# Strips of scores among the first projections, with the first layer norm in pairs, a sign chain on another engine and another load order

## The edit

In group 0 the eight strips of tile 7 take places in the ring between the projections, two behind each of the blocks 2 to 5. The first layer norm computes variance and deviation for two tiles at once on GpSimd, and tiles 0 to 3 are normalized by VectorE, tiles 4 to 7 by ScalarE. The chain that gives the two gates their sign and least size moves from VectorE to GpSimd, with six instructions in place of five. The codes of the first block are loaded ahead of the last two of four pieces of modulation weights. TensorE waits for the high part of a block's first weights, and for the low part only ahead of the first product that reads it. The scheduler's costs, arrival times and preferences have other values; the four tables are left out below.

```diff
@@ -71,13 +71,18 @@
 
 def ring_items():
 
-    items = [(0, "project", j, KT * c) for j in range(PROJ) for c in range(2)]
+    items = []
+    for j in range(PROJ):
+        items += [(0, "project", j, KT * c) for c in range(2)]
+        if j >= 2:
+            items += [(0, "scores", ORDER[0], u) for u in range(2 * (j - 2), 2 * (j - 1))]
     for n in range(NKV):
         strips = [(n, "scores", t, u) for t, u in HEADS]
         parts = [(n + 1, "project", j, u) for j in range(PROJ) for u in range(2 * KT)] if n < NKV - 1 else []
         among = parts[:2 * KT * AHEAD]
         for i, item in enumerate(strips):
-            items.append(item)
+            if n or i >= 2 * REP:
+                items.append(item)
             k = (len(strips) - ALONE, i + 1 - ALONE)
             while among and len(among) * k[0] > 2 * KT * AHEAD * (k[0] - k[1]):
                 items.append(among.pop(0))
...
@@ -210,10 +215,21 @@
     for i, t in enumerate(tiles):
         work.add("dve", 0.68, "stats", t, n, ready(t), arrival(i))
         work.add("dve", 0.15, "aggregate", t, n, [("stats", t, n, 0)])
-        work.add(*(("dve", 0.3) if n else ("pool", 0.45)), "variance", t, n, [("aggregate", t, n, 0)])
-        work.add("pool", 0.65, "deviation", t, n, [("variance", t, n, 0)])
-        work.add("act", 0.2, "shift", t, n, [("deviation", t, n, 0)])
-        work.add("act", 0.6, "normed", t, n, [("shift", t, n, 0)] + [("turn", 5, 5, 0)] * n)
+        if n:
+            work.add("dve", 0.3, "variance", t, n, [("aggregate", t, n, 0)])
+            work.add("pool", 0.65, "deviation", t, n, [("variance", t, n, 0)])
+            work.add("act", 0.33, "shift", t, n, [("deviation", t, n, 0)])
+            work.add("act", 0.72, "normed", t, n, [("shift", t, n, 0), ("turn", 5, 5, 0)])
+        elif i % 2:
+            work.add("pool", 0.28, "variance", t // 2, n, [("aggregate", t, n, 0)])
+            work.add("pool", 0.75, "deviation", t // 2, n, [("variance", t // 2, n, 0)])
+            if t >= ST // 2:
+                work.add("dve", 0.17, "shift", t // 2, n, [("deviation", t // 2, n, 0)])
+            for j in (t - 1, t):
+                if t < ST // 2:
+                    work.add("dve", 0.48, "normed", j, n, [("deviation", t // 2, n, 0)])
+                else:
+                    work.add("act", 0.75, "normed", j, n, [("shift", t // 2, n, 0)])
...
-X_ARRIVAL, MOD_ARRIVAL = (6.4, 7.9, 9.4, 10.9), 12.2
-CODES_ARRIVAL, ROPE_ARRIVAL, CONSTANTS = (17.2, 18.4, 22.2, 23.4, 24.6, 26.0), 21.0, 27.0
+X_ARRIVAL, MOD_ARRIVAL = (5.5, 6.9, 8.4, 9.9), (10.8, 12.1, 14.9, 16.2)
+CODES_ARRIVAL, ROPE_ARRIVAL, CONSTANTS = (14.0, 18.4, 22.2, 23.4, 24.6, 26.0), 21.0, 27.0
...
-    table.add("dve", 2.2, "gate_sign", 0, 0, [("columns", 2, KT - 1, 0)])
+    table.add("pool", 3.2, "gate_sign", 0, 0, [("columns", 2, KT - 1, 0)])
...
-NEAR, LATE, SETTLE = 0.45, 0.085, 26.4
-PREFERENCE, LEAD = 3.4, 31.9
+NEAR, LATE, SETTLE = 0.45, 0.085, 38.1
+PREFERENCE, LEAD = 5.7, 16.5
...
@@ -889,8 +924,9 @@
             for i in range(ST // 2):
                 x_pair(i)
             for c in range(KT):
+                if c == KT // 2:
+                    first_codes(0)
                 mod_piece(0, c)
-            first_codes(0)
             first_codes(1)
             sp.dma_start(cos_s[:, :], cos_t).then_inc(rope_loaded, 16)
             sp.dma_start(sin_s[:, :], sin_t).then_inc(rope_loaded, 16)
@@ -947,16 +983,41 @@
 
...
+            def variance(i):
+
+                t = 2 * i
+                pool.wait_ge(ln_stats, ln(t + 1, 0))
+                pool.tensor_scalar(stats[:, pair(t), 2], stats[:, pair(t), 1], EPS, 1.0, ALU.add, ALU.mult).then_inc(ln_var, 1)
+                if t >= ST // 2:
+                    pool.tensor_scalar(stats[:, pair(t), 4], stats[:, pair(t), 0], -1.0, 1.0, ALU.mult, ALU.mult).then_inc(ln_var, 1)
 
             def deviation(t, n):
 
-                pool.wait_ge(ln_var, 2 * ln(t, n))
-                pool.tensor_tensor(stats[:, t, 3:4], stats[:, t, 2:3], small[:, 24:25], ALU.pow).then_inc(ln_rstd, 1)
...
+                    pool.tensor_tensor(stats[:, pair(2 * t), 3], stats[:, pair(2 * t), 2], small[:, 24:25].to_broadcast([P, 2]),
+                                       ALU.pow).then_inc(ln_rstd, 1)
+
+            def gate_sign():
+
+                gate_, sign, size = mod_col[:, 4:6, :].rearrange("p v c -> p (v c)"), small[:, 48:56], small[:, 56:64]
+                pool.wait_ge(mod_cols_done, columns_of(2, KT - 1))
+                pool.tensor_scalar(sign, gate_, 0.0, 2.0, ALU.is_ge, ALU.mult).then_inc(gate_chain, 1)
+                pool.wait_ge(gate_chain, 1)
+                pool.tensor_scalar(sign, sign, -1.0, 1.0, ALU.add, ALU.mult).then_inc(gate_chain, 1)
+                pool.wait_ge(gate_chain, 2)
+                pool.tensor_tensor(size, gate_, sign, ALU.mult).then_inc(gate_chain, 1)
+                pool.wait_ge(gate_chain, 3)
+                pool.tensor_scalar(size, size, 0.25, 1.0, ALU.max, ALU.mult).then_inc(gate_chain, 1)
+                pool.wait_ge(gate_chain, 4)
+                pool.tensor_tensor(gate_, size, sign, ALU.mult).then_inc(gate_chain, 1)
+                pool.wait_ge(gate_chain, 5)
+                pool.wait_ge(scale_o_loaded, 16)
+                pool.tensor_tensor(scale_o[:, :, :], scale_o[:, :, :],
+                                   mod_col[:, 4, :].unsqueeze(2).to_broadcast([P, KT, NKV * REP]), ALU.mult).then_inc(gate_chain, 1)
...
+            def shift(i):
+
+                t = 2 * i
+                dve.wait_ge(ln_rstd, deviations_of(i, 0))
+                dve.wait_ge(ln_var, vars_of(i, 0))
+                dve.tensor_tensor(stats[:, pair(t), 5], stats[:, pair(t), 4], stats[:, pair(t), 3], ALU.mult).then_inc(ln_shift, 1)
+
+            def normed(t):
+
+                dve.wait_ge(ln_rstd, deviations_of(t // 2, 0))
+                dve.tensor_scalar(x_in[:, t, :], x_in[:, t, :], stats[:, t, 0:1], stats[:, t, 3:4],
+                                  ALU.subtract, ALU.mult).then_inc(ln_normed_a, 1)
...
-            def gate_sign():
-
-                gate_, sign, size = mod_col[:, 4:6, :].rearrange("p v c -> p (v c)"), small[:, 48:56], small[:, 56:64]
-                dve.wait_ge(mod_cols_done, columns_of(2, KT - 1))
-                gate_link(dve.tensor_scalar(sign, gate_, 0.0, 2.0, ALU.is_ge, ALU.mult))
-                gate_link(dve.tensor_scalar(sign, sign, -1.0, None, ALU.add))
-                gate_link(dve.tensor_tensor(size, gate_, sign, ALU.mult))
-                gate_link(dve.scalar_tensor_tensor(gate_, size, 0.25, sign, ALU.max, ALU.mult))
-                dve.wait_ge(scale_o_loaded, 16)
-                gate_link(dve.tensor_tensor(scale_o[:, :, :], scale_o[:, :, :],
-                                            mod_col[:, 4, :].unsqueeze(2).to_broadcast([P, KT, NKV * REP]), ALU.mult))
...
-                    pe.wait_ge(*((w_first_lo_a, j + 1) if low_on_pool(j) else (w_first_lo_b, j - 1)))
+                    pe.wait_ge(w_first_hi, j + 1)
                 if j == 0:
                     pe.wait_ge((x_lo_done, h_lo_done)[c], kt + 1)
-                mm = product(project_at(0, j, KT * c), (w_hi[:, kt, j * HD:(j + 1) * HD], w_first_lo[kt // 2][:, kt % 2, j * HD:(j + 1) * HD]),
-                             (h_hi[:, kt, c * CH:(c + 1) * CH], h_lo[:, kt, c * CH:(c + 1) * CH]), kt == 0, kt == KT - 1)
+                dst, cols, tokens_ = project_at(0, j, KT * c), slice(j * HD, (j + 1) * HD), slice(c * CH, (c + 1) * CH)
+                pe.matmul(dst, w_hi[:, kt, cols], h_hi[:, kt, tokens_], start=kt == 0, stop=False)
+                pe.matmul(dst, w_hi[:, kt, cols], h_lo[:, kt, tokens_], start=False, stop=False)
+                if kt == 0:
+                    pe.wait_ge(*((w_first_lo_a, j + 1) if low_on_pool(j) else (w_first_lo_b, j - 1)))
+                mm = pe.matmul(dst, w_first_lo[kt // 2][:, kt % 2, cols], h_hi[:, kt, tokens_], start=False, stop=kt == KT - 1)
...
```

More of the change, by code:

```diff
@@ L286, in program_tasks @@
     for c in range(KT):
-        table.add("dve", 1.9, "columns", 0, c, [("silu_copy", 0, 0, 0)], MOD_ARRIVAL + 1.3 * c)
+        table.add("dve", 1.6, "columns", 0, c, [("silu_copy", 0, 0, 0)], MOD_ARRIVAL[c])
         table.add("dve", 1.5, "columns", 2, c, [("silu_rows", 1, 0, 0), ("columns", 0, c, 0)], 28.0 + 1.3 * c)
@@ L294, in program_tasks @@
             table.add("dve", 0.68, "w_scaled", j, part, [("w_low", 0, 0, 0)] * (j == PROJ - 1), CODES_ARRIVAL[j])
-        table.add("act", 0.54, "w_high", j, 0, [("w_scaled", j, 1, 0)])
-        table.add(*(("pool", 1.1) if low_on_pool(j) else ("dve", 1.3)), "w_low", j, 0, [("w_high", j, 0, 0)])
+        table.add("act", 0.6, "w_high", j, 0, [("w_scaled", j, 1, 0)])
+        table.add(*(("pool", 1.8) if low_on_pool(j) else ("dve", 1.3)), "w_low", j, 0, [("w_high", j, 0, 0)])
     more(0, table)
@@ L446 @@
-TILE_FAVOUR = {"acc_turn/0": 4.1, "acc_turn/3": -3.6, "acc_turn/4": 10.8, "acc_turn/5": -9.3, "acc_turn/6": -17.7,
[9 rows of a table removed]
```

(80 more changed lines are left out.)

## The computation

```python
mod = (_silu(L0_c) @ L0_wmod).reshape(L0_c.shape[0], 6, 1, -1)
sa, ca, ga, sb, cb, gb = (mod[:, 0], mod[:, 1], mod[:, 2], mod[:, 3], mod[:, 4], mod[:, 5])
ga = (2 * (ga >= 0) - 1) * jnp.maximum(jnp.abs(ga), 0.25)
gb = (2 * (gb >= 0) - 1) * jnp.maximum(jnp.abs(gb), 0.25)
h = _layernorm(x, axis=-1) * (1 + ca) + sa
x = x + ga * _L0_attn_ref(h, ...)
h = _layernorm(x, axis=-1) * (1 + cb) + sb
x = x + gb * _L0_ffn_ref(h, ...)
# in the attention
w = (qw.astype(jnp.float32) - ZERO) * jnp.repeat(scales, GS, axis=0)
q = _apply_rope(q, cos, sin)
k = _apply_rope(k, cos, sin)
scores = jnp.einsum('bhqd,bhkd->bhqk', q, k) / math.sqrt(HD)
scores = jnp.where(causal[None, None], scores, jnp.finfo(scores.dtype).min)
attn = jax.nn.softmax(scores.astype(jnp.float32), axis=-1).astype(q.dtype)
ctx = jnp.einsum('bhqk,bhkd->bhqd', attn, v)
```

## Baseline

| what | value |
|---|---|
| time, median of 3 runs | 964.18 us (963.58 to 965.98) |
| time of the profiled execution | 963.85 us |
| its span in the trace | 962.1 us |
| TensorE busy (share of the span) | 929.6 us (97%) |
| VectorE busy | 873.0 us (91%) |
| ScalarE busy | 750.7 us (78%) |
| GpSimd busy | 763.7 us (79%) |
| chain of waits, by engine | TensorE 72%, GpSimd 11%, VectorE 8%, issue 5%, ScalarE 3% |

### Profiler output for the unedited kernel

One profiled execution on the slowest core, in us unless ns is written; L12 is line 12 of the kernel. 1 busy time (PEld: TensorE's weight loads), 2 busy tenths in 40 slices (PEclk: granted clock), 3 DMA queues, 4 the chain that ended last, 5 costly groups with the idle time before them and its releaser, 6 DMA issues.

```text
span 962.1 us, 17693 instructions
## 1 busy us (share of the span) xinstructions
PE 929.6 (97%) x5406; PEld 801.0 (83%) x5406; DVE 873.0 (91%) x2147; ACT 750.7 (78%) x1577; POOL 763.7 (79%) x745
## 2 busy tenths in 40 slices
PE   4988999999999999999999999999999999999998
PEld 3766888898888988898888988898888988997776
DVE  5997999999989999899989999999998999888874
ACT  6667898788977887788887897788878887788641
POOL 4877789767996889868996889878996799667830
PEclk9999999999999999999999999999999999999999
DMA  9331100101010010101010010101010002011002
GB/s 323 123 124 52 56 1 1 56 1 39 18 35 23 22 34 18 39 2 50 7 40 18 23 35 18 39 12 45 1 45 13 23 1 67 16 62 57 25 8 81
DMA packets 20879, 39.73 MB, mean 41 GB/s; under 512 B 3241, under 2 KB 6705, under 8 KB 20785
## 3 DMA queue, kind: packets, MB, share of 16 engines
q1 hardware_dynamic: 20784, 38.60, 12.5%
HBM read 36.50 MB, written 2.10 MB: 40 GB/s over the span
## 4 chain that ended last, share of the span: by engine, by line
PE 72%; POOL 11%; DVE 8%; issue 5%; ACT 3%; DMA 0%; POOLq 0%; SPq 0%; DVEq 0%; ACTq 0%
PE ring L1780 14%; PE bank L1816 10%; PE bank L1694 6%; PE bank L1696 6%; PE bank L1695 6%; PE ring L1800 5%; PE ring L1801 5%; PE ring L1802 5%; PE bank L1839 4%; PE bank L1840 4%; POOL acc L1063 3%; POOL prob L1070 3%; POOL w_hi L1042 1%; DVE proj_f L1479 1%; POOL proj_f L1029 1%
## 5 line engine op out<-in xcount | busy, mean ns | idle before, releaser
L1070 POOL TENSOR_SCALAR prob<-prob,inv_sum 128x1024 f32<-128x1024 f32 (+7 forms) x256 | 192.5, 760 | 98.0 <-DVE inv_sum L1504 95.8
L1251 ACT ACTIVATE prob<-prob,neg_max 128x1024 f32<-128x1024 f32 (+7 forms) x256 | 198.1, 778 | 60.3 <-DVE neg_max L1545 58.2
L1552 DVE TENSOR_TENSOR pt_lo<-bank,pt_hi 128x512 fp32r<-128x512 f32 x288 | 196.7, 683 | 19.2 <-ACT pt_hi L1123 18.5
L1123 ACT ACTIVATE pt_hi<-bank 128x512 fp32r<-128x512 f32 x288 | 171.7, 598 | 38.7 <-PE bank L1696 32.7
L1816 PE MATMUL bank<-ident,prob 128*128 128x128 f32 x1152 | 171.8, 273 | 3.0 <-DVE pt_lo L1552 2.4
L1816 PEld LDWEIGHTS bank<-ident,prob 128*128 128x128 f32 x1152 | 140.0, 140 | 31.7 <-DVE pt_lo L1552 5.6
L1780 PE MATMUL ring<-h_hi,w_hi 128*128 128x512 f32 x336 | 138.6, 412 | 2.6 <-POOL w_hi L1042 1.4
L1800 PE MATMUL ring<-k_hi,q_hi 128*128 128x512 f32 (+5 forms) x384 | 137.2, 357 | 4.0 <-DVE neg_max L1545 3.7
L1545 DVE CUSTOM_DVE_ANT_0 prob<-ring,mask 128x512 f32<-128x512 f32 (+5 forms) x256 | 135.2, 530 | 3.4 <-PE ring L1802 3.0
L1839 PE MATMUL bank<-ctx_hi,wo_codes 128*128 128x256 f32 x512 | 133.9, 288 | 3.5 <-ACT part_b L1285 3.0
L1780 PE MATMUL ring<-h_lo,w_hi 128*128 128x512 f32 x336 | 132.3, 394 | 0.0
(11 more groups left out here) (207 smaller groups left out, 2177.5 us busy)
## 6 DMA issues: line engine op xcount, KB each, us to landing
w_int<-in_qkv_w SPq DMA_DIRECT2D x28, 384.0 KB, 3.0
w_int<-in_o_w SPq DMA_DIRECT2D x32, 256.0 KB, 2.6
acc<-in_mod_t SPq DMA_DIRECT2D x12, 512.0 KB, 6.5
prob<-in_hid SPq DMA_DIRECT2D x4, 512.0 KB, 5.1
out_x<-acc SPq DMA_DIRECT2D x8, 256.0 KB, 2.0
prob<-in_first_s SPq DMA_DIRECT2D x5, 256.0 KB, 9.0
cos_s<-in_hid SPq DMA_DIRECT2D x4, 256.0 KB, 3.9
sin_s<-in_hid SPq DMA_DIRECT2D x4, 256.0 KB, 3.1
```

The lines of the kernel that those rows point to most:

```text
L1070: ins = pool.tensor_scalar(probs(t, g), probs(t, g), inv_sum[:, u:u + 1], 1.0, ALU.mult, ALU.mult)
L1123: act.activation(dst, src, ACT.Copy).then_inc(done, 1)
L1251: ins = act.activation(probs(t, h + i), probs(t, h + i), ACT.Exp, bias=neg_max[:, u:u + 1], scale=-1.0, accum_out=row_sum[:, u:u + 1])
L1552: dve.tensor_tensor(pt_lo[:, u, :], pt_ps[u][:, :], f32(pt_hi[:, u, :]), ALU.subtract).then_inc(pt_lo_done, 1)
```

## Measured

Slower: a run takes 0.84% more time than it did.

With the change the kernel took 973.62 us (971.76 to 973.89, 4 runs) beside 965.08 us before on the same chip: a ratio of 1.0084, interval 1.0066 to 1.0102. By that ratio it is slower by 8.1 us. The profiled execution of the changed kernel has a span of 972.1 us against 962.1 us; these are single executions, so the 10.0 us between them is not the measure of the change.

A forecast was written before the change was run, and what follows sets the result against it. TensorE was taken to bound the body, so gains lay in group 0: 2.5, 3.3 and 1.8 us, together 7.6 us, against perhaps 0.6 us of new waits. So 964.2 minus 7.0 gave about 957.2 us, between 952.5 and 963.0 us.

The forecast's parts named there:

- reorder the body, where little idle time is left to win: Later groups: retuned scheduler weights change the order, matmul work is unchanged, TensorE already busy 99.16 of 100 us; no gain counted.
- 1.5% in each stretch of the body: Later groups, strongest way to slower: new order costs TensorE 12 us over eight 100 us stretches, ending 969 us; slower 0.09.
- The start of the projections: Group 0: TensorE begins at 25.12 us after waiting 3.40 us for GpSimd's low part of first weights; gain 2.5 us.
- The wait for VectorE's maximum behind three strips of scores: Group 0: TensorE's 3.33 us wait goes with the sign chain on GpSimd and maxima spread over projections; gain 3.3 us.
- the lower clock behind it: Group 0: nine matmuls after that wait start 0.43 instead of 0.23 us apart; without the pause, gain 1.8 us.
- 0.6 us together with all others: Group 0: new waits from full VectorE, strips sharing three banks with projections, rotated queries from GpSimd; perhaps 0.6 us lost.

## Review

### Why the prediction was wrong

The prediction was 957.2 us, a gain of 7.0 us. The kernel lost 8.1 us. Set side by side as ratios to the kernel before on the same chip:

- the changed start alone (all later tasks in the old order) took 967.83 us: +0.34%, 3.3 us lost where 7.0 us of gain were forecast;
- the new order of the body, the groups between the start and the last one, gains 0.52%, 5.0 us (963.37 us with changed start and body but the old order at the end);
- the new order of the last group costs 1.02%, 9.8 us, the difference between that kernel and the changed one.

**The main cause is the third, the new order of the last group, and the prediction had no term for it.** It said of the new preferences that they "reorder the body, where little idle time is left to win" and put the danger at 1.5% in each stretch of the body. That step failed twice: the body became 5.0 us faster, and the last group, which the prediction never looked at, lost 9.8 us. The place where this order lost is where work ahead runs out and the queues hold single long waits. Put on the kernel before alone, the new order of the last group made it 977.72 us, 12.8 us slower. Its causes in the trace of the changed kernel: GpSimd does two products that wait for a late load (3.77 us) ahead of the low part of the second layer's weights that TensorE needs, and TensorE stands 4.12 us at 906.83 us; ScalarE holds the context of tile 4 behind the high part of the LoRA weights, which waits for the same load; and at the very end the twelve matmuls of the feed-forward layer's dense product that once covered a chain of small steps are already done, so TensorE waits 1.91 us and runs its last six matmuls at the lower clock, 3.1 us in all. With GpSimd's low part moved ahead of the two products nothing came back (974.64 us); with the context moved ahead on ScalarE as well the kernel took 969.17 us, 3.7 us less than the changed kernel by the ratios. The 3.1 us at the end and the remaining part of the 9.8 us were read from the traces and from swapping the whole end, not undone one by one.

A further part lies ahead of the late load. Set at equal matmul work (each matmul counted with the usual distance to the next one of its shape in the kernel before, an estimate from the two traces), the changed kernel is 2.8 us ahead at 850 us of the kernel before and 0.6 us behind at 895 us. In that stretch TensorE waits 1.14 us at 881.91 us for a step of ScalarE and 0.85 us at 893.55 us for VectorE, and has matmuls at the lower clock from 886.91 us on. No run undoes any of this.

**The start of the projections, 2.5 us of gain forecast.** TensorE did begin its projections earlier, at 20.21 us instead of 25.12 us. But it ran out of input at once (timeline of TensorE in the changed kernel):

```profile
20.21 0.78 PE L1833 MATMUL ring<-h_hi,w_hi 128*128 128x512 f32 x1
...
23.00 0.80 PE L1833 MATMUL ring<-h_hi,w_hi 128*128 128x512 f32 x1 [1.17 <-DVE h_lo L1529]
...
31.38 0.50 PE L1833 MATMUL ring<-h_hi,w_hi 128*128 128x512 f32 x1 [1.74 <-POOL h_lo L1079]
```

At the last low part of the tokens, made by GpSimd, the lead was 32.23 - 31.38 = 0.85 us. The wait for the weights that the change took away had hidden this one; 0.58 us of it was already to be seen at 32.23 us in the trace of before, and I didn't follow it.

**The wait for VectorE's maximum behind three strips of scores, 3.3 us, and the lower clock behind it, 1.8 us.** Both went, as forecast, and both came back elsewhere (same timeline):

```profile
46.76 0.47 PE L1871 MATMUL ring<-k_hi,q_hi 128*128 128x512 f32 x1 [2.43 <-POOL q_lo L1079]
...
48.11 0.63 PE L1872 MATMUL ring<-k_lo,q_hi 128*128 128x512 f32 x1
48.53 0.63 PE L1873 MATMUL ring<-k_hi,q_lo 128*128 128x512 f32 x1
...
57.88 0.50 PE L1833 MATMUL ring<-h_hi,w_hi 128*128 128x512 f32 x1 [0.83 <-DVE proj_f L1489]
```

The first strip waits in TensorE's queue for rotated queries from GpSimd, with ready projections behind it, and about eight matmuls after it run 0.2 us slow each. That is 2.43 + 0.83 + 1.6 = 4.9 us against the 5.1 us removed. The prediction had named this wait and priced it at 0.6 us together with all others, without a row for it. The 1.6 us belong to this trace: in the kernel with the changed start alone the wait is there with 2.41 us, and no matmul behind it is slow. The last strip of tile 7 starts its last matmul at 72.85 us, 0.69 us earlier than before. A strip put behind the block that VectorE and GpSimd are still rotating was a wait here, however full TensorE's own queue was. Still, with the strips behind the projections again, and the order that the scheduler then chose, the kernel with the changed start alone is 2.5 us slower (970.33 us against 967.83 us), so taking the strips out again is no remedy.

Why the start alone is 3.3 us slower in time, when the traces show the last strip of tile 7 slightly early, is only partly settled. At equal matmul work, estimated as above, its trace is 0.6 us ahead at 72 us of the kernel before and 1.4 us behind at 105 us. 1.8 us of that arise between 95 and 105 us, where TensorE has short waits for VectorE, ScalarE and GpSimd (the longest 0.61 us, for a normalization on GpSimd), and about as much arises there in the changed kernel too. By 160 us it is 2.2 us behind. But the kernel of before with only the order of the last group changed, which has the old start, is 2.2 us behind at that place too; its trace shows 13 matmuls of 0.6 us or more behind the wait for VectorE's maximum, where the kernel before has 7, and 5 more at 85 us. So the position in a single trace varies by as much as the effect, and only the timed ratio carries it.

**TensorE's clock.** In the changed kernel matmuls of 512 columns stand 0.43 us apart soon after the waits of 4.12, 2.43 and 1.91 us, and most others 0.23 us. A granted clock of 0.87 from 40 to 50 us shows the same: part of that stretch ran at 1.2 GHz in place of 2.4 GHz. The Trainium skill, "TensorE: Matmul & The Clock Gate", section "Wait — 56ns, not 53.3ns?", gives 426.7 ns at 1.2 GHz and 215.7 ns at 2.4 GHz for 512 columns; the trace agrees on the first with 0.43 us and has 0.23 us for the second, and the measurement is what the sums above use. A wait did not bring the lower clock each time, though (timelines of TensorE, first the changed start alone, then the changed kernel with GpSimd's low part moved):

```profile
47.19 0.47 PE L2011 MATMUL ring<-k_hi,q_hi 128*128 128x512 f32 x1 [2.41 <-POOL q_lo L1219]
47.50 0.40 PE L2012 MATMUL ring<-k_lo,q_hi 128*128 128x512 f32 x1
```

```profile
966.28 0.47 PE L1765 MATMUL bank<-k_hi,q_hi 128*128 128x512 f32 x1 [1.91 <-DVE q_lo L1738]
966.59 0.39 PE L1766 MATMUL bank<-k_lo,q_hi 128*128 128x512 f32 x1
```

In both the matmuls that follow start 0.23 us apart. So of the 3.1 us at the end only the wait of 1.91 us stood in every trace with the new end, and the clock's part came and went. With both tasks moved there was no wait of over 1.2 us between 900 and 911 us, and no matmul of 512 columns over 0.50 us.

### What to carry to other kernels

A term "this wait goes" is only as good as the next releaser in line: look in the same rows for the second-latest input of the instruction that waits, and price that. When a change alters a scheduler's preferences, compare the order of tasks around late loads and at the very end of every in-order queue first. In this kernel a body with TensorE busy for 99.16 us of 100 still had 5.0 us to win by its order, and the last group had 9.8 us to lose. And cutting one kernel's order and continuing with the other's splits such a change into start, body and end; the price of one part can depend on what stands ahead of it, as the last group's did (9.8 us behind the new body, 12.8 us behind the old).

### What the runs showed of the hardware

The chain that gives the gates their sign was dear on VectorE while GpSimd was busy beside it. In the kernel before its middle instructions on 128x8 elements took 1.19 to 1.22 us each, while the same work took 0.20 to 0.27 us each on GpSimd in the changed kernel (0.27, 0.20, 0.20, 0.25, 0.20 us from 73.92 us). During the chain on VectorE, GpSimd ran tensor operations of about 1.27 us back to back from 61.45 to 67.69 us, and VectorE's 128x8 instructions ended at 64.03, 65.26 and 66.49 us, beside the ends of theirs (timeline of GpSimd, kernel before; the first and the last row hold two operations each):

```profile
61.45 2.56 POOL L978 TENSOR_TENSOR acc<-acc,prob 128x512 f32<-128x512 f32 x2
63.97 1.27 POOL L1029 TENSOR_TENSOR proj_f<-proj_f,rot_b 128x512 f32<-128x512 f32 x1
65.20 2.49 POOL L1018 TENSOR_TENSOR q_lo<-proj_f,q_hi 128x512 fp32r<-128x512 f32 x2
```

The Trainium skill, "SBUF — State Buffer", section "SBUF: two separate sides", says that VectorE and GpSimd share one pair of ports under an exclusive lock for the whole instruction, for a VectorE operation in a 2-port mode or with two inputs in SBUF against one of GpSimd that reads SBUF. Two of the three slow instructions, of 1.20 and 1.19 us, have two such inputs, and the trace fits the lock for them; no run here isolates it. Not every small instruction suffers: the 129 reciprocals of row sums (one or two columns) that ran beside a busy GpSimd in the kernel before took 0.17 us at most, as those beside an idle one. Moving the chain shortened it from 5.5 us to 2.0 us.

The timed runs of one kernel also spread more than those of before: the one with changed start and body and the old order at the end took 961.09 to 966.72 us in 10 runs, while the kernel before took 963.91 to 966.81 us in 19.
